# Attention on Trainium2: the product of the exponentials with the reciprocals of their sums goes from VectorE to GpSimd

**Profiler page.** One profiled execution on the slowest core, in us unless ns is written; L12 is line 12 of the kernel. 1 busy time (PEld: TensorE's weight loads), 2 busy tenths in 40 slices (PEclk: granted clock), 3 DMA queues, 4 the chain that ended last, 5 costly groups with the idle time before them and its releaser, 6 DMA issues.

```text
span 2927.6 us, 48150 instructions; the slowest of 8 cores (2894.1 to 2927.6 us)
## 1 busy us (share of the span) xinstructions
PE 2392.9 (82%) x16340; PEld 1127.5 (39%) x16340; DVE 1875.4 (64%) x1903; ACT 1786.8 (61%) x2520; POOL 1379.8 (47%) x716
## 2 busy tenths in 40 slices
PE   6655887688867888686766999989878887999999
PEld 2222333233322333232222444434556563444444
DVE  3476999899998999999996554330367673300000
ACT  2465997689866898677771753753244434743643
POOL 1355998689976899787872100200172135100000
PEclk8877998899988999798877999999989998999999
DMA  7546333443344455341115676232101112222224
GB/s 189 159 104 88 84 91 87 136 123 85 82 115 110 127 107 99 80 120 43 44 38 184 209 237 198 72 119 76 39 16 38 30 52 76 70 79 73 79 90 148
DMA packets 129422, 292.35 MB, mean 100 GB/s; under 512 B 16576, under 2 KB 25216, under 8 KB 126736
## 3 DMA queue, kind: packets, MB, share of 16 engines
q1 hardware_dynamic: 125152, 254.37, 28.8%
q0 software_dynamic: 4032, 34.90, 8.0%
HBM read 295.74 MB, written 57.90 MB: 121 GB/s over the span
## 4 chain that ended last, share of the span: by engine, by line
PE 51%; DVE 17%; ACT 14%; issue 11%; DMA 6%; POOL 1%; SPq 1%; DVEq 0%; ACTq 0%; POOLq 0%
PE ps L2004 15%; PE ps L2021 14%; DVE X L1495 11%; ACT AR L1350 8%; PE ps L2083 5%; PE ps L1188 3%; PE ps L1080 3%; ACT L1350 2%; PE ps L1164 1%; PE ps L2155 1%; DMA AR<-ip_bf 1%; PE ps L1065 1%; DMA AR<-w2c 1%; PE ps L1134 1%; ACT L1334 1%
## 5 line engine op out<-in xcount | busy, mean ns | idle before, releaser
L1495 DVE TENSOR_TENSOR_SCAN X<-AR,ps 128x512 bf16<-128x512 f32 x1024 | 1201.1, 1243 | 73.2 <-PE ps L1164 59.0
L971 POOL TENSOR_TENSOR AR<-X 128x2048 bf16<-128x2048 bf16 x256 | 1040.3, 4064 | 56.4 <-DVE X L1495 56.3
L1350 ACT ACTIVATE AR<-AR 128x512 f32<-128x512 f32 x1024 | 652.3, 711 | 17.1 <-DVE X L1495 16.3
L2004 PE MATMUL ps<-AR 128*128 128x512 bf16 x2048 | 448.0, 380 | 13.5 <-ACT AR L1865 13.5
L2021 PE MATMUL ps<-AR 128*128 128x512 bf16 x2048 | 444.9, 380 | 10.1 <-ACT AR L1865 10.1
L1164 PE MATMUL ps<-AR 64*128 64x128 bf16 x4096 | 214.8, 228 | 289.4 <-DVE X L1495 275.5
L1865 ACT ACTIVATE AR<-AR 128x1024 bf16<-128x1024 bf16 x256 | 258.9, 1047 | 158.0 <-DMA AR<-w1c 82.9
L1966 DVE TENSOR_TENSOR X<-AR,X 128x512 f32<-128x512 f32 x64 | 43.3, 692 | 476.6 <-ACT AR L1906 476.2
L1080 PE MATMUL ps<-X,AR 128*128 128x512 bf16 x1024 | 274.7, 415 | 48.9 <-DMA AR<-ip_bf 24.3
L1164 PEld LDWEIGHTS ps<-AR 64*128 64x128 bf16 x4096 | 130.0, 98 | 470.5 <-issue 470.3
L1188 PE MATMUL ps<-AR 128*128 128x512 bf16 x1024 | 304.6, 426 | 5.7 <-POOL AR L971 5.7
(11 more groups left out here) (142 smaller groups left out, 2521.7 us busy)
## 6 DMA issues: line engine op xcount, KB each, us to landing
AR<-w SPq DMA_DIRECT2D x64, 512.0 KB, 5.6
AR<-w1c SPq DMA_DIRECT2D x128, 256.0 KB, 2.7
AR<-w2c SPq DMA_DIRECT2D x128, 256.0 KB, 3.8
AR<-ip_bf SPq DMA_DIRECT2D x112, 256.0 KB, 4.4
AR<-x_fm SPq DMA_DIRECT2D x80, 256.0 KB, 4.9
AR<-op_bf SPq DMA_DIRECT2D x32, 512.0 KB, 5.6
AR<-cdg SPq DMA_DIRECT2D x48, 256.0 KB, 3.5
X<-ip_pk SPq DMA_DIRECT2D x16, 512.0 KB, 6.5
```

Source lines behind the costliest of these rows:

```text
L971: gp.e.tensor_tensor(out=flat(C.hc[J % 2]).rearrange("p (k e) -> p k e", k=2), in0=C.hh[J % 4], in1=C.cbc[q % 2][:, 2 * j:2 * j + 2, :], o ...
L1350: act.e.activation(out=C.dec[P % 4][:, n, :], in_=C.dtt[s % 2], func=AF.Exp, scale=C.av[:, c, 2 * p + n:2 * p + n + 1]).then_inc(S["act_ex ...
L1495: f = ve.e.tensor_tensor_scan(out=C.hh[J % 4][:, P % 2, n * TQ:(n + 1) * TQ], data0=C.dec[P % 4][:, n, :], data1=b[:, :, n], initial=0.0 i ...
L2004: i = pe.e.matmul(pairs[m][:, ch * 512:ch * 512 + 512], C.wu[n % NW][:, k, :], xn[ch][:, k, :], start=(k == 0), stop=(k == 7))
```

**Timings so far.**

- time before, median of 3: 2931.84 us (2929.69 to 3163.3)
- profiled execution, own time: 2929.52 us
- its span (slowest core, core 1): 2927.6 us
- PE busy in the span: 82%
- VectorE (DVE) busy: 64%
- ScalarE (ACT) busy: 61%
- GpSimd (POOL) busy: 47%
- 32 products (L2292) in all: from 2105.2 to 2443.4 us
- 2104 to 2213 us: PE, DVE, POOL busy: 83.5, 75.2, 71.0 of 109 us
- 2213 to 2380 us: the same: 147.9, 116.6, 9.7 of 167 us
- 2380 to 2445 us: the same: 47.6, 46.0, 41.6 of 65 us

**Reference program.**

```python
def _layernorm(x, axis=-1, eps=1e-5):
    m = jnp.mean(x, axis=axis, keepdims=True)
    v = jnp.var(x, axis=axis, keepdims=True)
    return (x - m) / jnp.sqrt(v + eps)
...
    def _L0_attn_b_ref(x, Wq, bq, Wk, bk, Wv, bv, Wo, bo):
...
        N, S, E, H = (4, 4096, 1024, 16)
        D = E // H
        n, s, e = x.shape
        h, d = (H, D)
        scale = 1.0 / math.sqrt(d)

        def proj(W, b):
            y = jnp.einsum('nse,fe->nsf', x, W) + b
            return y.reshape(n, s, h, d).transpose(0, 2, 1, 3)
        Q = proj(Wq, bq)
        K = proj(Wk, bk)
        V = proj(Wv, bv)
        scores = jnp.einsum('nqhd,nkhd->nhqk', Q, K) * scale
        attn = jax.nn.softmax(scores, axis=-1)
        out = jnp.einsum('nhql,nlhd->nqhd', attn, V)
        out = out.reshape(n, s, e)
        return jnp.einsum('nse,fe->nsf', out, Wo) + bo
...
    x = L0_attn_a_x
    # --- layer 0 (hybrid) ---
    x = x + _L0_attn_a_ref(_layernorm(x, axis=-1), ...)
    x = x + _L0_ffn_ref(_layernorm(x, axis=-1), ...)
    x = x + _L0_attn_b_ref(_layernorm(x, axis=-1), ...)
    x = x + _L0_ffn_ref(_layernorm(x, axis=-1), ...)
    return x
```

**Patch.** The product `aa = ee * (1 / sum)` moves from VectorE's `normal` to a new function of GpSimd's program, with a semaphore of its own name, `gp_aa`. GpSimd does it at the "nm" item of the common list, so in its order the product stands between those of its norm pieces that surround that item. The sum and the reciprocal stay on VectorE; the subtraction into `ee` now waits for GpSimd's product of the group before, and so does the next sum, since it overwrites `sm`.

```diff
--- before.py
+++ after.py
@@ -65,7 +65,7 @@
     "ve_al1", "ve_al2", "act_sign", "pe_w1", "act_gelu", "pe_w2", "act_w2", "ve_x",
 
     "act_bq", "pe_qkv", "act_q", "ve_k", "ve_v", "pe_sc", "ve_mx", "ve_ee",
-    "act_ee", "ve_sm", "ve_aa", "pe_vtok", "act_vtok", "pe_at", "act_at",
+    "act_ee", "ve_sm", "gp_aa", "pe_vtok", "act_vtok", "pe_at", "act_at",
     "pe_av", "act_av", "pe_wo", "ve_wo",
 )
 
@@ -1766,7 +1766,7 @@
     q.wait_ge("pe_qkv", 192)
     q.wait_ge("pe_wo", 24)
     q.wait_ge("act_av", NG)
-    q.wait_ge("ve_aa", NG)
+    q.wait_ge("gp_aa", NG)
     q.wait_ge("act_at", NG)
     q.wait_ge("gp_lap", 32)
 
@@ -2059,10 +2059,22 @@
 
 
 def gp_attn(gp, C, N, A):
+    S = C.sem
+
+    def product(g):
+        gp.wait_ge("ve_sm", 2 * g + 2)
+        gp.wait_ge("pe_at", g - 1)
+        gp.e.tensor_tensor(
+            out=C.aa[g % 2], in0=C.ee,
+            in1=C.sm.unsqueeze(2).broadcast_to([128, 8, 128]),
+            op=ALU.mult).then_inc(S["gp_aa"], 1)
+
     wait_ffn(gp)
     for it in A.items:
         if it[0] in ("sums", "lap"):
             gp_norm(gp, C, N, it)
+        elif it[0] == "nm":
+            product(it[1])
 
 
 def pe_attn(pe, C, N, A):
@@ -2123,7 +2135,7 @@
         f.then_inc(S["pe_vtok"], 1)
 
     def a_transpose(g):
-        pe.wait_ge("ve_aa", g + 1)
+        pe.wait_ge("gp_aa", g + 1)
         b = bank(("at", g)).bitcast(BF16)
         for i in range(8):
             f = pe.e.matmul(b[:, i * 128:(i + 1) * 128], C.aa[g % 2][:, i, :],
@@ -2274,7 +2286,7 @@
         ve.e.tensor_reduce(out=C.mx, in_=ps, axis=AX.XY,
                            op=ALU.max).then_inc(S["ve_mx"], 1)
         ve.wait_ge("ve_mx", g + 1)
-        ve.wait_ge("ve_aa", g)
+        ve.wait_ge("gp_aa", g)
         ve.e.tensor_tensor(
             out=C.ee.rearrange("p t (r k) -> p t r k", r=2), in0=ps,
             in1=C.mx.unsqueeze(2).unsqueeze(3)
@@ -2283,16 +2295,11 @@
 
     def normal(g):
         ve.wait_ge("act_ee", g + 1)
+        ve.wait_ge("gp_aa", g)
         ve.e.reduce_sum(out=C.sm, in_=C.ee,
                         axis=AX.X).then_inc(S["ve_sm"], 1)
         ve.wait_ge("ve_sm", 2 * g + 1)
         ve.e.reciprocal(out=C.sm, in_=C.sm).then_inc(S["ve_sm"], 1)
-        ve.wait_ge("ve_sm", 2 * g + 2)
-        ve.wait_ge("pe_at", g - 1)
-        ve.e.tensor_tensor(
-            out=C.aa[g % 2], in0=C.ee,
-            in1=C.sm.unsqueeze(2).broadcast_to([128, 8, 128]),
-            op=ALU.mult).then_inc(S["ve_aa"], 1)
 
     def wo(it):
         _, n, i, m = it
```

**Predicted.** Attention was taken as bound by a ring over one buffer of exponentials, with PE's evacuations queued behind VectorE's subtraction. Norms +22, +9 and +6 us and quiet groups 2 us summed to +39 us: 2971 us, between 2948 and 2998.

**Outcome.** The edit cost 0.57% of the run time.

The changed kernel takes 2947.64 us (median; 2940.22 to 2949.99) against 2930.77 us before, a ratio of 1.0057 with a 95% interval of 1.0032 to 1.0081: 17 us slower. In some executions, of any of these kernels, the cores of one die, sometimes of both, hold a lower clock and the time is some per cent longer; ratios, stage times and the medians of the experiments leave them out, the 2930.77 us has one such execution among its four (2929.69 us without it), and where a kernel had too few others only its stage times are given.

What follows compares the result with a forecast made beforehand.

Steps and rivals of the forecast that it cites:

- The mechanism of the loss: Attention beside layer norms: the product stands in GpSimd's queue behind up to three norm pieces, 14.3 us with the product.
- quiet groups: Sixteen attention groups: the subtraction waits for GpSimd's product, so nothing is won; 0 to +6 us, 2 us in the sum.
- the length of a product on GpSimd: GpSimd's product of 1024 columns: estimated at 2.5 us from 1.26 us for an f32 operation of 512 columns.
- The step from one group to the next: Quiet stretch, reciprocal's end to next subtraction: 2.71 us before; maxima then run beside the product, at worst 0.3 us more.
- The stage of the first two norms: Attention beside the first two norms: late products cost +22 us in the first, about 9 us in the second.
- a count in which product 3 ends near 2152 us: First norm, from its first apply piece: product 4 near 2166, product 5 near 2187 against its subtraction at 2164.84: +22 us.
- The last two norms: Third and fourth norms: pieces take 2.8 us, groups are 10 to 13 us apart; about +6 us.
- little of the loss is given back later: After the late products: PE is busy throughout, so little of the +39 us is given back.
- The rival, that PE has enough banks and work ready to hide late products: Attention: late products hidden, not slower, about 2920 us; no chance of its own, faster by over 2% had 0.01.
- Its other half, that VectorE then serves PE's evacuations sooner: Same rival: VectorE, freed of 32 products of 1.23 to 2.73 us, serves PE's evacuations sooner.

**Why the prediction was wrong.**

The forecast was 2971 us, +39, between 2948 and 2998. The kernel took 2947.6, +17 us: slower as forecast, but less than half of it, and just under the range. The mechanism of the loss, a product waiting in GpSimd's queue behind pieces of the layer norms, was right; terms of the sum were mis-sized, and that of the quiet groups had the wrong sign. Group 10 to group 26 here means from the subtraction of group 10 to that of group 26; times of stretches are medians of the 8 cores.

**The main cause of the loss** is the order of GpSimd's queue. Between two products stand up to three pieces of the layer norms, and the product has to wait for them although its operands are ready. VectorE waits for the product in front of its next subtraction (one buffer of exponentials), and PE waits for the evacuations behind that subtraction. From the subtraction of group 3 to that of group 10 it takes 100.3 us instead of 77.5. With GpSimd's product in groups 0 to 10 alone the kernel took 2951 us, ratio 1.0074. With two norm pieces between products instead of three in seven of the groups, the same stretch took 71.6 us, against 70.9 for VectorE's product with the same order. The Trainium skill, "TensorE: Matmul & The Clock Gate", in its table at the head, calls the queues of ScalarE, VectorE and GpSimd strict first in, first out. The trace agrees: a reciprocal was ready at 2164.68 us and the product began at 2173.34, behind the additions of the next norm's sums.

**The step that failed first: the length of a product on GpSimd.** It was estimated at 2.5 us, as twice the 1.26 us of an f32 operation of 512 columns. It takes 1.90 us. The forecast took the length of a GpSimd instruction to be proportional to its columns, though the two shapes also differ in output type and in that one operand here is one number repeated 128 times. Which of these makes it shorter, or whether a part of the 1.26 us does not grow with the columns, was not tried. The Trainium skill, "GPSIMD Engine Reference", section 3.1, gives about 2.6 cycles an element at 1.2 GHz for a two-input operation; estimated from this figure of the Trainium skill, 1024 elements take 2.2 us. The measured 1.90 us is below both.

**The quiet groups**, in which GpSimd has only one set of sums besides, were forecast at 0 to +6 us. They give 7.8 us back (group 10 to group 26: 170.8 us before, 163.0 after). The step from one group to the next was seen rightly: the maxima move beside the product, and the next subtraction waits for the product instead of for product and maxima in series. From the reciprocal's end to that subtraction it is now 2.20 us instead of 2.71, 0.5 us a group; with a product of 2.5 us and the same hand-overs it would be 2.8 us, an estimate, and nothing would be won. PE gets the gain through evacuations of K and V that come sooner: over four of these groups it waits 1.1 us for them instead of 2.7. With GpSimd's product in groups 11 to 25 alone that stretch took 164.2 us and the kernel 0.998 of before (0.9957 to 1.0002). This term is about 10 us of the 22 us missed: +2 forecast, -7.8 measured.

**The stage of the first two norms**, group 3 to group 10, was forecast at +31 us (22 and 9) and measured at +22.8 (17.1 up to group 6, 5.6 after it; some 25 us when the slowest cores are compared with each other). The 22 us came from a count in which product 3 ends near 2152 us. It started about 2 us too late: in the trace before, product 2 begins at 2132.91, and 2.5 us for it and 14.3 us for three pieces and product 3 end at 2149.7.

```profile
2132.91 1.65 DVE L2292 TENSOR_TENSOR AR<-AR 128x1024 bf16<-128x1024 f32 x1 [0.17 <-DVE AR L2289]
```

One product and three apply pieces were put at 14.3 us and took 13.2: 0.6 us from the product, the rest because the records of neighbouring instructions overlap or sit closer than was assumed. The last six additions of a norm's sums take 8.30 us where the trace before had 9.12. This term is about 8 us of the 22 us missed.

**The last two norms** were forecast at +6 us and measured at +4.6: -0.4 up to the last subtraction, +5.0 between it and the last FFN. There the product of group 31 waits behind three apply pieces, and the transposes, the product with V and the output projection wait for it. With the product on GpSimd in groups 26 to 31 alone that end took 34.9 us instead of 30.5.

**That little of the loss is given back later** held: with the product on GpSimd in groups 0 to 10 alone, groups 10 to 26 took 169.8 us against 170.8.

**The rival, that PE has enough banks and work ready to hide late products**, is refuted: PE idles 36.5 instead of 19.2 us between the subtractions of groups 2 and 10, and its mean granted clock falls from 0.91 to 0.82 of the upper level, 2.4 GHz, as the stretch has more time at the lower one, 1.2 GHz, behind its pauses (1.86 us for eight matmuls at a granted clock of 0.50, behind a pause of 6.9 us). Its other half, that VectorE then serves PE's evacuations sooner, came true in the quiet groups alone.

**What to carry to other kernels.**

When work moves to an engine that has a queue of its own, price the wait in that queue by the pieces that stand between two pieces of the moved work, and compare their sum with the period of the loop: 13.2 us, and once 19.8 us with a norm's sums, against groups 8 to 11 us apart lost 17 us in three groups, while two pieces to a group lost 0.7 us in seven. Where nothing else stood in the queue the same move was a gain, since the moved work ran beside the next step of VectorE. So spread the pieces before you judge the move, and then compare with the old kernel in the same order of pieces: here that left 0.9974 against 0.9984 of the time before, no clear gain. Read an instruction's length from a row of its own shape, and treat a length scaled from another shape as a range.

**What the runs showed of the hardware that was not expected.**

- GpSimd needs 1.26 us for 512 columns of f32, 1.90 us for 1024 columns of f32 with one repeated operand and bf16 output, and 2.4 us for 512 columns to bf16 where the output is strided (L1647 beside norms 6 and 7; 1.27 us where the output is contiguous, beside norms 8 and 9).
- Before the change, VectorE's product took 1.23 us alone and up to 2.73 us while GpSimd was at work; 47.2 us in all for the 32, where 32 times 1.226 is 39.2. The subtraction, which reads PSUM, stayed between 1.22 and 1.23 us throughout. Part of what VectorE is relieved of is this collision.

```profile
L2292 DVE TENSOR_TENSOR AR<-AR x32: 1225/1226/2732, 2105.2 to 2443.4; 128x1024 bf16<-128x1024 f32 x32
```

```profile
L2067 POOL TENSOR_TENSOR AR<-AR x32: 1892/1896/1985, 2099.2 to 2455.5; 128x1024 bf16<-128x1024 f32 x32
```

These are the two products by line, before and after (shortest, median and longest in ns). On GpSimd the product is steady. The Trainium skill, "SBUF — State Buffer", section "Who interferes with whom", says that a VectorE instruction with two inputs in SBUF contends with a GpSimd instruction that reads SBUF, and one with at most one SBUF input, outside the modes that use two ports, does not. The trace agrees: the product before has two SBUF inputs and is stretched; the subtraction has one, the sum and the maxima one or none, and they keep 1.20 to 1.23 us beside GpSimd's product.

- Taking one of three norm pieces out of seven groups made the kernel before faster in groups 6 to 10 by 6.6 us (41.9 instead of 48.5). These pieces are items of the list that all engines share, so PE's and VectorE's parts of them move too. In that stretch PE was busy 34.7 us with 477 matmuls instead of 38.0 us with 497, at a mean granted clock of 0.92 instead of 0.89. Which part of the pieces does it was not tried.
